# A GNN of four layers on one core: the gathers of layers 2 and 3 run two quads ahead in place of four

### Which function is being tuned?

```python
def _L2_gnn_ref(h, edge_index, e, w1, b1, w2, b2, wg, bg, wu, bu):
    src, dst = (edge_index[0], edge_index[1])
    msg_in = jnp.concatenate([h[src], h[dst], e], axis=-1)
    messages = jax.nn.silu(msg_in @ w1 + b1) @ w2 + b2
    gates = jax.nn.sigmoid(msg_in @ wg + bg)
    messages = messages * gates
    agg = jax.ops.segment_sum(messages, dst, num_segments=n)
    ...

def _L3_gnn_ref(node_input, ..., edge_src, edge_dst, edge_attr, edge_scalars, w_lin1_s, w_lin1_v, fc_w1, fc_w2, w_lin2_s, w_lin2_v):
    s = s @ (w_lin1_s / jnp.sqrt(jnp.float32(MUL)))
    v = jnp.einsum('nui,uw->nwi', v, w_lin1_v / jnp.sqrt(jnp.float32(MUL)))
    h = jax.nn.silu(edge_scalars @ ...) * SILU_NORM
    w = h @ (fc_w2 / ...)                      # w0, w1, w2, w3: 32 columns each
    se = s[edge_src]
    ve = v[edge_src]
    mid_s0 = w0 * se * es
    mid_s1 = w3 * jnp.einsum('eui,ei->eu', ve, ev) / SQRT3
    mid_v0 = (w1 * se)[:, :, None] * ev[:, None, :]
    mid_v1 = (w2 * es)[:, :, None] * ve
    ...
    ns = jax.ops.segment_sum(mid_scal, edge_dst, num_segments=N) * inv
    nv = jax.ops.segment_sum(mid_vec, edge_dst, num_segments=N) * inv
    ...

x = x + _L2_gnn_ref(relu(layernorm(x)), ...)
x = x + _L3_gnn_ref(relu(layernorm(x)), ...)
```

### What does the change do?

In layers 2 and 3 the wait before quad number Q asks for Q-1 freed quads in place of Q-3, and it begins with the third quad in place of the fifth. The ring, its slots, the gathers and all other engines' work stay as they are. Layer 1, whose wait is written with the same line, keeps its distance of four.

```diff
@@ -723,8 +723,9 @@
                 ring = RING1 if layer == 1 else RING
                 for n in range(ITEMS if layer == 2 else ROWS):
                     k = n % ring
-                    if n % 4 == 0 and n >= RING:
-                        pool.wait_ge(freed, n // 4 - 3)
+                    ahead = 4 if layer == 1 else 2
+                    if n % 4 == 0 and n >= 4 * ahead:
+                        pool.wait_ge(freed, n // 4 + 1 - ahead)
                     to, of = (G1[:, k, 0:D] if layer == 1 else G[:, k, 0:wid]), (src_it if layer == 2 else src_row)
                     pool.indirect_dma_start(to, None, tab,
                                             bass.IndirectOffsetOnAxis(ap=of[:, n:n + 1], axis=0)).then_inc(quad_in[n // 4 % 4], 16)
```

### Where does the old version spend its time?

The page is one execution under the profiler, slowest core; times in us unless marked ns, Lnnn a source line. Parts: engine busy times, 40 slices in busy tenths (PEclk is TensorE's granted clock), DMA queues, the critical chain, the costliest instruction groups (busy, mean ns, idle before and its releaser), DMA issues. The chain is left out here.

```text
span 5327.7 us, 110357 instructions
## 1 busy us (share of the span) xinstructions
PE 4155.4 (78%) x21433; PEld 3149.3 (59%) x21434; DVE 3478.0 (65%) x11121; ACT 1898.3 (36%) x5420; POOL 3752.4 (70%) x3284
## 2 busy tenths in 40 slices
PE   2888888888884477777677899999999688888777
PEld 2666666666663355555555677777777555555556
DVE  6666565665563633333334788888888688888886
ACT  2322222222221122222222444444444455555553
POOL 1788888888885377777772377777777277777772
PEclk9555555555555777777778999999999888888899
DMA  5666666565666255555553466666665233333332
GB/s 171 104 90 92 90 90 92 89 92 89 93 89 123 67 180 179 182 177 183 175 182 126 144 195 193 195 196 194 194 196 182 56 57 57 56 56 56 57 56 58
DMA packets 789017, 659.35 MB, mean 124 GB/s; under 512 B 409548, under 2 KB 678827, under 8 KB 787282
## 3 DMA queue, kind: packets, MB, share of 16 engines
q0 software_dynamic: 211152, 281.46, 26.1%
q1 hardware_dynamic: 574902, 374.38, 24.8%
q10 hardware_dynamic: 2812, 2.00, 0.1%
HBM read 461.08 MB, written 227.98 MB: 129 GB/s over the span
## 5 line engine op out<-in xcount | busy, mean ns | idle before, releaser
L697 POOL DMA_INDIRECT sums<-work,idx x832 | 1289.9, 1550 | 322.9 <-issue 176.7
L1464 DVE TENSOR_TENSOR x_and_big<-psum,x_and_big 128x129 f32 (+2 forms) x2496 | 827.2, 331 | 801.8 <-PE psum L831 498.9
L729 POOL DMA_INDIRECT G<-table,src_it x832 | 865.9, 1041 | 324.8 <-issue 253.3
L729 POOL DMA_INDIRECT G<-table,work x782 | 768.5, 983 | 269.2 <-issue 234.2
L729 POOL DMA_INDIRECT x_and_big<-table,work x782 | 761.1, 973 | 273.9 <-issue 234.2
L866 PE MATMUL psum<-work 128*128 128x128 f32 x1664 | 633.4, 484 | 188.5 <-DVE work L1511 160.9
L1111 ACT ACTIVATE work<-psum,work 128x128 f32<-128x128 f32 x832 | 305.8, 368 | 1071.2 <-PE psum L858 1065.3
L866 PEld LDWEIGHTS psum<-work 128*128 128x128 f32 x1664 | 415.1, 309 | 379.0 <-DVE work L1511 375.4
L958 PE MATMUL psum<-x_and_big,oh 128*128 x1664 | 515.7, 464 | 130.3 <-DVE x_and_big L1648 118.4
L858 PE MATMUL psum<-x_and_big,work 128*128 x1664 | 593.6, 460 | 0.0
L1503 DVE TENSOR_SCALAR work<-G,src_it 128x128 f32<-128x128 int32 x832 | 272.9, 328 | 391.7 <-PE psum L866 386.2
(11 more groups left out here) (234 smaller groups left out, 7173.2 us busy)
## 6 DMA issues: line engine op xcount, KB each, us to landing
e_pre<-work SPq DMA_DIRECT2D x208, 512.0 KB
work<-e_pre SPq DMA_DIRECT2D x208, 512.0 KB
G<-e_meta SPq DMA_DIRECT2D x832, 64.0 KB, 3.2
work<-e_a SPq DMA_DIRECT2D x832, 32.0 KB
e_a<-in_edge_attr_dram SPq DMA_DIRECT2D x51, 488.0 KB
sums<-work,idx POOLq DMA_INDIRECT x832
G<-table,src_it POOLq DMA_INDIRECT x832
sums<-x_and_big POOLq DMA_DIRECT2D x4, 3264.0 KB
```

The lines of the kernel that those rows point to most:

```text
L697: pool.indirect_dma_start(sums[k % COPIES], bass.IndirectOffsetOnAxis(ap=idx[:, k:k + 1], axis=0), z_out[:, k, :], None, compute_op=ALU.ad ...
L729: pool.indirect_dma_start(to, None, tab, bass.IndirectOffsetOnAxis(ap=of[:, n:n + 1], axis=0)).then_inc(quad_in[n // 4 % 4], 16)
L1464: v.tensor_tensor(to, ps, to, ALU.add).then_inc(EDGE[layer]["acc_done"], 1)
```

### How long did it take before?

| | |
|---|---|
| time before, median of 3 | 5331.01 us (5325.7 to 5331.67) |
| profiled execution, own time | 5329.35 us |
| its span | 5327.7 us |
| busy: PE, DVE, GpSimd, ACT | 4155.4, 3478.0, 3752.4, 1898.3 us |
| gathers of layer 2, first and last issue | 2999.9 and 4118.1 us |
| gathers of layer 3, first and last issue | 4234.0 and 5239.7 us |

### Faster or slower?

Change in run time: +0.5%.

The changed kernel takes 5356.44 us (median of 8 runs, 5350.07 to 5361.42) against 5329.87 us before (8 runs, 5325.7 to 5331.84): a ratio of 1.005, 95% interval 1.0039 to 1.0061. It is slower by some 26.6 us. The profiled execution spans 5356.6 us, 28.9 us more than the one before.

A forecast was written before the change was run, and what follows sets the result against it. It took layer 3 to be bound by GpSimd's gathers (5.14 us a quad), with DVE almost equally loaded. Loop-end waits of 17 to 36 us and 1.5 us at the start were taken as 28 us: 5359 us, 8 in 10 between 5337 and 5384.

The forecast's parts named there:

- the whole loss into layer 3 and none into layer 2: Layer 3 loses 17 to 36 us at loop ends plus 1.5 us at its start; layer 2 does not change.
- the count at one instant: Layer 3, at 4732.56: GpSimd starts quad 97 as DVE has just freed quad 94; the new limit would await quad 95.
- The forecast was 28 us: Layer 3: added waits, taken as 28 us from 17 to 36 us at loop ends and 1.5 us at the start.
- 12 loop ends at 3 us: Layer 3: GpSimd idle about 3 us at each of 12 DVE loop ends, if nothing is given back; upper figure 36 us.
- a lower bound of 17: Layer 3, low end of the loss: at a clean 5.0 us a quad, each round of 16 grows by only 1.4 us.
- a stop of 4.56 us less 0.5 us and less 1 us: Layer 3 loop end: DVE's stop, less 0.5 us waited anyway, less 1 us GpSimd has to spare, leaves about 3 us.
- The wait at the layer's start: Start of layer 3: an added wait of 1.5 us.
- The rival that failed: GpSimd, held back, meets fewer DVE operations that stretch gathers, making up each wait: about 5332 us; same 0.16, faster 0.06.

### Why was the prediction right?

- **The cause.** The change makes the kernel 26.6 us slower (5356.44 against 5329.87 us) because in layer 3 DVE stops for 4.2 to 4.5 us at each of ten jumps back of its 16-quad loop, and with only two quads of lead GpSimd, whose gathers set the layer's pace, has to stop with it. It stood for 24.2 us at those ten places, 21.2 us more than the 0.3 us that precede any gather. With DVE's loop written out as straight code the ten waits were gone and the same lead of two quads cost nothing (5320.67 us, against 5323.5 us with four quads and the same straight code). With three quads and the loop left in place the time was that of the kernel before (ratio 1.0004, 0.9994 to 1.0013).
- **The layer.** The prediction put the whole loss into layer 3 and none into layer 2, where DVE waits for gathers in three quads out of four and frees each of them in good time. It held: with the shorter lead in layer 2 alone the ratio was 0.9999 (0.9989 to 1.0008).
- **The reading behind it.** Before the change GpSimd's gathers had no gap beyond the 0.3 us that stand before each (782 in 1005.7 us, 5.14 us a quad), and DVE needed 4.57 us a quad but stopped now and then. Two engines that are almost equally loaded, one of them in jerks, need a buffer as long as the jerk. Adding up busy times would not have shown it: before the change GpSimd hardly waited for DVE at all, and the limit seemed to be slack. What showed it was the count at one instant: GpSimd began quad 97 just as DVE had freed quad 94, where the new limit would have asked for quad 95.
- **The size of the terms.** The forecast was 28 us; the medians differ by 26.6 us, and the terms read from the trace add up to 28.2 us, all in layer 3. That they are so close is in part luck, since two terms were mis-sized and one was left out. The prediction counted 12 loop ends at 3 us; there are 10, since the loop runs from quad 16 to quad 191 in 11 turns, and each cost 2.1 us. That is 21.2 us where the term alone would have given 36; the 28 us was taken between this and a lower bound of 17. The 3 us were a stop of 4.56 us less 0.5 us and less 1 us that GpSimd was thought to have to spare. It had more: with two quads of lead the median quad was freed 2.05 us before the gather that needs it, and after a wait that distance is 0.27 us, so some 1.8 us were to spare. The wait at the layer's start was 1.1 us for a forecast of 1.5. The term that was left out is in the next item.
- **The rival that failed, and the term left out.** The prediction named stretched gathers as what might give the wait back: held to DVE's pace, GpSimd would meet fewer of DVE's operations that stretch a gather. The forecast itself counted nothing for them. It met more: issuing took 774.4 us in place of 768.5 us, 5.9 us more. In the changed kernel 4.7 us of stretch have a fixed place: after each loop end the quad after the awaited one is let go by the end of DVE's product (L1628), so its first gather starts inside the one-hot build that follows, and at all ten loop ends it took 1.40 to 1.43 us in place of 0.95. But with three quads of lead, where no such wait is left, issuing also took 4.3 us more than before. So the shorter lead goes with more stretch in either case, and why is not shown.
- **What it was not.** TensorE's clock had no part: over layer 3 the granted clock was 0.85 before and 0.84 after, and with DVE's straight code it was 0.80 in a layer that was faster. The stop was not TensorE's either, though the trace names a matmul as the releaser at half of the stops: with TensorE's loop left as it is and DVE's written out no stop remained.

### What carries over to other kernels?

How far a producer must run ahead followed here from the longest stop of the consumer, not from its mean pace. A quad takes 5.0 us to issue, some 1.7 us to land after its last gather is issued and 1.7 us to be read, 8.4 us of the 10 us that two quads of lead give. A stop of 4.3 us does not fit into the rest, and a third quad gives 5 us more. Look for such stops in the consumer's timeline at the period of its loop; straight code in place of the loop took the need away, and here gave 10 us by itself (5323.5 against 5333.49 us, four quads of lead in both).

### What did the runs show of the hardware?

**A loop's end on DVE.** At each jump back of the 16-quad loop DVE stood still for 4.2 to 4.6 us before its first accumulation. That includes a load of registers, which at the other places in the loop makes a gap of 1.24 us, so the jump itself accounts for some 3 us. Written out, the same work had no gap of over 1.7 us before its accumulations. In layer 2, whose loop is four quads long, such gaps are 1.3 us at most (50 of them, 62.9 us in the kernel before), the register load included, though a jump stands at each: it is not every jump that costs 3 us. The packets of one of the instruction queues fell with the long loop, from 118 in the kernel before (first fence) to 87 in the two-quad kernel with straight code (second fence; packets, MB, share of 16 engines):

```profile
q14 instruction: 118, 0.97, 0.1%
```

```profile
q14 instruction: 87, 0.70, 0.0%
```

That the stop is the fetch of the loop's head is thus likely, but no run isolates it. The Trainium skill, in "Runtime: NRT & Kernel Launch", section Instruction fetch mechanics, says that a taken branch whose target is no longer held makes the engine fetch that page before it goes on; the fall in packets and in stops agrees with it.

**Two inputs in SBUF on DVE stretch a gather.** In layer 3 of the changed kernel 123 gathers took over 1.0 us, by its timeline, and 122 of them started within the one-hot build or less than 0.1 us before it, whose inputs are both in SBUF; they ended 0.81 to 0.83 us after it did, the other started within L1640, a product whose inputs are in SBUF too. In the kernel before 93 gathers took over 1.0 us: 85 started by the one-hot build in the same way, the other 8 within that same product (L1639 there). In that kernel some 250 gathers started while L1464, with one input in PSUM, had at least 0.2 us still to run, and each took 0.94 to 0.96 us. This is read from the timelines; no run moved an input. Over the usual 0.947 us, these gathers added 28.5 us before (93 gathers), some 34 us after (123) and some 21 us with four quads and straight code (125). The phase of the two engines, more than the number of meetings, thus sets the added time, and most of the straight code's gain, some 7.5 of the 8.6 us of issuing that it saved with four quads, came from there.
